# Images stage of a fused token, attention and expert kernel: second token tile ahead of the values, weighting ahead of the decay, patches' rests ahead of the power

## Chip, cores and metric

The kernel runs on one core of a Trainium2 chip. The metric is the time of one execution on the device in microseconds, the median of a few runs. A core has TensorE (PE in the profile; PEld is its weight load), VectorE (DVE), ScalarE (ACT), GpSimd (POOL) and SyncE (SP, which here only issues transfers). Each engine works through its own list of instructions in order and waits on semaphores that the others raise.

## The reference, cut to what matters

Sixteen images pass through one layer. Tokens come from patches, text is put behind them, attention has a decay in place of a softmax, and a mixture of 128 experts (6 chosen for each token) and a shared expert follow.

```
tokens = patches @ W.T + b;  h = concat([cls, tokens]) + pos_embed;  h = concat([h, txt])   # 325 rows x 192 per image
y1 = layernorm(h);  q, k, v = split(y1 @ W_qkv + b_qkv)
h  = h + ((q @ k.T) / sqrt(192) * decay_mask) @ v
y2 = layernorm(h);  sig = sigmoid(y2 @ Wg.T)
chosen = the 6 largest of sig + e_bias;  w = sig[chosen] / sum * 2.5
out = h + sum over chosen experts of w * expert(y2)  + shared_expert(y2)
```

## The kernel before, in words

The program has an images stage (up to about 240 us of the span) and then the shared expert and the experts. The images stage is a software pipeline over the images: step `n` finishes image `n` (second normalisation, logits, choice of experts for image `n - 1`), does the attention of image `n + 1` and makes the token rows of image `n + 2`. Steps 0 and 1 are written out, steps 2 to 13 are hardware loops, and the last two images are written out together with the start of the shared expert. Every engine has its own function `step(n)`, and the order inside it is put down by hand.

Large products keep float32 accuracy by splitting an operand into a high part (ScalarE copies it to fp32r) and a rest (VectorE or GpSimd subtracts the high part): `hi` and `lo` in the names. An image has 325 rows: two tiles of 128 and one of 69.

In one step the work around the change is this.

- **TensorE** (`step`, L1228): transposes of y1 of image n+1 (`turn`, L1167 and L1170); first token tile of image n+2 (`tokens(n+2, 0)`, L1152, 12 matmuls); `query(n+1)` (L1182, ten matmuls); `value(n+1)` (L1131, 15 matmuls); second token tile (`tokens(n+2, 1)`, L1147 to L1149, 18 matmuls from image 4 on, which wait for the patches' rests `p_lo`); `running_counts(n-1)` (L1229); `score(n+1)` (L1201); transposes of y2 of image n; `attend(n+1)` (L1212), which waits for the decayed scores; `logits(n)` (L1131 again), which waits for the split y2.
- **VectorE** (`step`, L1667): `residual` (L1586, L1588), its statistics (L1537) and their aggregation (L1543), `split_turned` of y1 (L1548, L1551), `choose` for image n-1 (`choices`, `best_of`, `chosen_of`, L1612 to L1634), `query_lo` (L1598, L1600), `token_rows` (L1573, which waits for the second token tile) with statistics and aggregation, `decay` (L1606), `count_full` (L1663), `chosen_weights` (L1648), `split_lo` of y2 (L1556, L1557), `weight_sums` (L1654, L1658), and in most steps a piece of the shared weights' split (L1721, L1727).
- **ScalarE**: `turned` (L818), `patch_hi` (L880), `query_hi` (L842 to L845), y2 (L836), `values`, `counts`, `split_hi` (L825, L826), y1 (L836), `weights`, `sigmoid`.
- **GpSimd** (`step`): `rstd_pool(n2, n)` (L679 to L684: two small operations, a power, a product), `patch_low(n+2)` (L719), `text_rows(n+2)` (L714), `rstd_pool(n1, n+2)`.
- **SyncE**: stores of image n, loads for image n+3 (patches after the second token tile of n+2, text after its token rows).

The matmuls that end a stretch raise a semaphore: the last of the second token tile raises `tok_mm`, the last of `value` raises `v_mm` (ScalarE copies the values out behind it), the last of `attend` raises `pv_mm` (VectorE's residual waits for it).

Of the kernel before, what the change touches and what calls it, by code (L numbers as in the profile page):

```python
# [98 lines left out]
def wait_apart(eng, passed, *waits):  # L99


    for sem, v in waits:
        if not isinstance(v, int) or v > 0:
            eng.wait_ge(sem, v)
            eng.sem_inc(passed, 1)


def by_turns(n):

    return bass.ds((n % 2) * 3, 3)  # L110


def build(nc, xp, txt, wtok, wgu, wdn, wsg, wsu, wsd, w_first, c_base, c_late,
# [5 lines left out]
    with ExitStack() as ctx:  # L119
# [103 lines left out]
        n1, n2 = norm  # L223
# [278 lines left out]
        with nc.Block() as block:  # L502
# [171 lines left out]
            def rstd_pool(pool, c, n):  # L674

                wait_apart(pool, passed, (c["s_mv"], n + 1))
                if isinstance(n, int) and n == 1:
                    wait_apart(pool, passed, (c["s_rstd"], n))
                pool.tensor_scalar(c["ve"][:, :], c["mv"][:, :, 1], EPS, None, ALU.add)  # L679
                pool.tensor_scalar(c["below"][:, :], c["mv"][:, :, 0], -1.0, None, ALU.mult).then_inc(c["s_ve"], 1)  # L680
                wait_apart(pool, passed, (c["s_ve"], n + 1), (c["s_y"], n))
                pool.tensor_tensor(c["rstd"][:, :], c["ve"][:, :], half_neg[:, :], ALU.pow).then_inc(c["s_pow"], 1)
                wait_apart(pool, passed, (c["s_pow"], n + 1))
                pool.tensor_tensor(c["shift"][:, :], c["below"][:, :], c["rstd"][:, :], ALU.mult).then_inc(c["s_rstd"], 1)  # L684

            @block.gpsimd
            def _(pool):
# [29 lines left out]
                def patch_low(n):  # L717
                    pool.wait_ge(p_hi_ready, n - SPLIT_FROM + 1)
                    pool.tensor_tensor(p_lo[:, :, :], patches[:, :, 128:128 + REST], p_hi[:, :, :].bitcast(F32),  # L719
                                       ALU.subtract).then_inc(p_split, 1)  # L720

                def step(n):
                    begun = isinstance(n, int) and n == 0
                    if begun:
                        text_rows(n + 2)
                    rstd_pool(pool, n2, n)
                    if not isinstance(n, int) or SPLIT_FROM <= n + 2 < B:
                        patch_low(n + 2)
                    if not isinstance(n, int) or n < B - 2:
                        if not begun:  # L730
                            text_rows(n + 2)
                        rstd_pool(pool, n1, n + 2)
# [392 lines left out]
            def _(pe):  # L1125
# [106 lines left out]
                def step(n):  # L1232
                    more = not isinstance(n, int) or n < B - 1
                    ahead = not isinstance(n, int) or n < B - 2
                    if more:
                        turn(n1, n + 1)
                    begun = isinstance(n, int) and n == 0
                    if ahead:
                        tokens(n + 2, 1 if begun else 0)
                    if more:  # L1240
                        query(n + 1)
                        value(n + 1)
                    if ahead and not begun:
                        tokens(n + 2, 1)
                    if not isinstance(n, int) or n > 0:
                        running_counts(n - 1)
                    if more:
                        score(n + 1)
                    turn(n2, n)
                    if more:  # L1250
                        attend(n + 1)
                    logits(n)
# [148 lines left out]
                last = B - 1  # L1401
# [118 lines left out]
            def _(dve):  # L1520
# [14 lines left out]
                def stats(c, h, n):  # L1535
                    for t in range(3):
                        ins = dve.bn_stats(c["stats"][0:TL[t], t, :], h[0:TL[t], t, :])  # L1537
                    ins.then_inc(c["s_stats"], 1)
                    wait_apart(dve, passed, (c["s_stats"], n + 1))
                    if isinstance(n, int) and n == 1:  # L1540
                        dve.wait_ge(c["s_ve"], n)
                    for t in range(3):
                        ins = dve.bn_aggr(c["mv"][0:TL[t], t, :], c["stats"][0:TL[t], t, :])  # L1543
                    ins.then_inc(c["s_mv"], 1)
# [15 lines left out]
                def token_rows(n):  # L1560
                    dve.wait_ge(tok_mm, n + 1)
                    if isinstance(n, int) and n == 0:
                        dve.wait_ge(t1_in, 16)
                        for t in range(2):
                            ins = dve.tensor_tensor(h0[:, t, :], tok_0_ps[t], addend[:, t, :], ALU.add)
                        ins.then_inc(h0_ready, 1)
                    elif isinstance(n, int) and n == 1:
                        dve.wait_ge(t1_1_in, 16)
                        dve.tensor_tensor(h0[:, 3, :], tok_ps[:, 0:D], addend[:, 0, :], ALU.add)
                        dve.tensor_tensor(h0[:, 4, :], tok_ps[:, D:2 * D], addend_1[:, :], ALU.add).then_inc(h0_ready, 1)  # L1570
                    else:
                        dve.wait_ge(t1_in, 16 * n)
                        dve.tensor_tensor(h0[:, bass.ds((n % 2) * 3, 2), :],  # L1573
                                          tok_ps[:, 0:2 * D].rearrange("p (t c) -> p t c", t=2), addend[:, :, :],
                                          ALU.add).then_inc(h0_ready, 1)
                    if isinstance(n, int) and n < 2:
                        dve.wait_ge(text_in[n], 16)

                    wait_apart(dve, passed, (h0_ready, n + 1), (h0_txt, n - 1))
                    stats(n1, h0[:, by_turns(n), :], n)  # L1580

                def residual(n):
                    dve.wait_ge(pv_mm, n + 1)
# [8 lines left out]
                def residual_stats(n):  # L1592
                    dve.wait_ge(h1_ready, n + 1)
                    stats(n2, h1, n)

                def query_lo(n):
                    dve.wait_ge(q_hi_ready, 2 * n + 1)
                    dve.tensor_tensor(qA_lo[:, :], qA_ps, qA_hi[:, :].bitcast(F32), ALU.subtract).then_inc(q_lo_ready, 1)  # L1598
                    dve.wait_ge(q_hi_ready, 2 * n + 2)
                    dve.tensor_tensor(qB_lo[0:DB, :], qB_ps, qB_hi[0:DB, :].bitcast(F32), ALU.subtract).then_inc(q_lo_ready, 1)  # L1600

# [35 lines left out]
                def choose(n):  # L1637
                    choices(n)
                    best_of(n)
                    chosen_of(n)  # L1640
# [25 lines left out]
                def step(n, shared=None):  # L1666
                    ahead = not isinstance(n, int) or n < B - 2  # L1667
                    more = not isinstance(n, int) or n < B - 1
                    behind = not isinstance(n, int) or n > 0
                    residual(n)  # L1670
                    residual_stats(n)
                    if more:
                        split_turned(n + 1)
                    if behind:
                        choose(n - 1)
                    else:
                        token_rows(n + 2)
                    if more:
                        query_lo(n + 1)
                    if ahead and behind:  # L1680
                        token_rows(n + 2)
                    if more:
                        decay(n + 1)
                    if behind:
                        count_full(n - 1)
                        chosen_weights(n - 1)
                    split_lo(n)
                    if behind:
                        weight_sums(n - 1)
                    if shared is not None:  # L1690
                        shared()

                dve.wait_ge(pool_set, 2)
                token_rows(0)
                dve.wait_ge(wv_in, 16)
                dve.tensor_tensor(raw_v, raw_v, last_v, ALU.subtract).then_inc(v_raw_set, 1)
                dve.wait_ge(v_hi_set, 1)
# [4 lines left out]
                                            ALU.subtract)  # L1702
                ins.then_inc(qv_lo_set, 1)
                token_rows(1)
                split_turned(0)
                query_lo(0)
                dve.wait_ge(late_in, 16)
                decay(0)
                dve.wait_ge(cum_in, 16)
# [157 lines left out]
                _, width, tiles = AHEAD[0]  # L1867
                residual(last - 1)
                residual_stats(last - 1)
                split_turned(last)  # L1870
                choose(last - 2)
                query_lo(last)
                decay(last)
                count_full(last - 2)
                chosen_weights(last - 2)
# [1 line left out]
                weight_sums(last - 2)  # L1877
                residual(last)
                residual_stats(last)
                choices(last - 1)  # L1880
                best_of(last - 1)
                s_mul(0, width, 0, PACKED)
# [262 lines left out]
```

## Time and profile before

| | |
|---|---|
| median of 3 runs (lowest to highest) | 663.7 us (662.99 to 664.05) |
| profiled execution, its own time | 663.42 us |
| its span, from the first to the last instruction | 661.5 us |
| granted TensorE clock, mean | 0.997 |
| PE busy | 643.8 us (97%) |
| DVE busy | 507.8 us (77%) |
| ACT busy | 373.7 us (56%) |
| POOL busy | 227.0 us (34%) |

The time of an execution is a little longer than its span, since starting and ending the program lies around the span. A busy time counts each instruction from its start to its end. Matmuls are pipelined, so their ends overlap the next one's start: on TensorE, the distance from one group's start to the next one's start tells more than the sum of durations. In the timeline a bracket behind a row is the engine's idle time just ahead of it and what ended it.

### The profile page before, as it was taken

What the parts mean: (1) busy time and instruction counts of PE and PEld (TensorE: products, weight loads), DVE (VectorE), ACT (ScalarE), POOL (GpSimd) and SP (SyncE); (2) the same over time, 40 slices, a digit from 0 to 9 for tenths busy, and PEclk for the clock granted to TensorE, in tenths of its full rate; (3) what the DMA queues carried; (4) which work ended last, traced back from release to release, by engine and by line L of the source; (5) the groups of instructions that cost most, each with busy time, mean ns of one, the idle gap of its engine ahead of it and who ended that gap; (6) DMA issues with size and microseconds to landing.
All of it is one profiled execution on the core that took longest, in us unless ns stands there. A gap on an engine that the chain in (4) does not pass through costs nothing.

```text
span 661.5 us, 17464 instructions
## 1 busy us (share of the span) xinstructions
PE 643.8 (97%) x4877; PEld 618.5 (93%) x4878; DVE 507.8 (77%) x1553; ACT 373.7 (56%) x893; POOL 227.0 (34%) x326
## 2 busy tenths in 40 slices
PE   8999999999999999989999999999999999999997
PEld 7999889999899888879999999999999999999997
DVE  2668888888888888585878787878787878686863
ACT  1466666666566676454646464646464646464643
POOL 3222333433423310122343434343434343434340
PEclk9999999999999999999999999999999999999999
DMA  8364544535544222622435353545454544444452
GB/s 245 109 189 149 162 136 146 162 122 153 166 140 143 94 94 58 175 48 53 113 87 140 80 135 84 130 95 122 102 111 114 109 116 106 117 106 117 106 121 56
DMA packets 75045, 79.54 MB, mean 120 GB/s; under 512 B 6490, under 2 KB 66794, under 8 KB 75019
## 3 DMA queue, kind: packets, MB, share of 16 engines
q1 hardware_dynamic: 61498, 64.55, 32.2%
q0 software_dynamic: 11760, 12.31, 12.3%
q10 hardware_dynamic: 1760, 2.39, 1.2%
q8 instruction: 10, 0.16, 0.1%
q14 instruction: 17, 0.13, 0.1%
HBM read 51.91 MB, written 19.32 MB: 108 GB/s over the span
## 4 chain that ended last, share of the span: by engine, by line
PE 74%; DVE 11%; issue 5%; DMA 5%; SPq 2%; ACT 1%; POOL 1%; DVEq 1%; POOLq 0%; ACTq 0%
PE bank L1354 22%; PE bank L1319 12%; PE bank L1371 7%; PE bank L1131 6%; PE bank L1152 5%; PE bank L1182 3%; PE bank L1372 3%; PE bank L1333 2%; DVE stats L1537 2%; PE bank L1334 2%; PE bank L1335 2%; DMA h<-txt 2%; DMA down_w<-wdn 1%; DVE h L1573 1%; DVE w_raw L1648 1%
## 5 line engine op out<-in xcount | busy, mean ns | idle before, releaser
L1839 DVE TENSOR_TENSOR s_inter<-s_gate,bank 128x384 f32<-128x384 f32 (+1 forms) x112 | 60.2, 538 | 43.1 <-PE bank L1354 35.0
L1371 PE MATMUL bank<-s_dn,s_in_hi 128*128 128x384 f32 (+1 forms) x287 | 87.7, 367 | 1.0 <-DVE s_in_lo L1847 1.0
L968 ACT ACTIVATE s_gate<-bank 128x384 f32<-128x384 f32 (+1 forms) x112 | 53.2, 477 | 57.6 <-PE bank L1354 57.1
L764 POOL DMA_INDIRECT result<-y_rows,put_idx x40 | 66.5, 1662 | 55.9 <-DVE y_rows L1826 40.2
L1354 PE MATMUL bank<-all_hiA,s_hi 128*128 (+4 forms) x210 | 73.8, 351 | 2.1 <-DVE s_inter L1839 2.1
L1372 PE MATMUL bank<-s_dn,s_in_lo 128*128 128x192 f32 (+1 forms) x287 | 72.1, 251 | 0.0
L1354 PE MATMUL bank<-all_B,s_hi 128*128 (+4 forms) x210 | 70.2, 334 | 0.0
L1354 PE MATMUL bank<-all_B,s_lo 128*128 (+4 forms) x210 | 70.2, 334 | 0.0
L1354 PE MATMUL bank<-all_loA,s_hi 128*128 (+4 forms) x210 | 70.0, 333 | 0.0
L1354 PE MATMUL bank<-all_hiA,s_lo 128*128 (+4 forms) x210 | 69.8, 332 | 0.0
L960 ACT ACTIVATE gate<-bank 116x192 f32<-116x192 f32 x80 | 26.5, 331 | 66.7 <-PE bank L1319 66.5
L836 ACT ACTIVATE y<-h,shift,rstd 128x192 f32<-128x192 f32 (+4 forms) x96 | 45.6, 538 | 25.4 <-POOL shift L684 25.0
L1371 PEld LDWEIGHTS bank<-s_dn,s_in_hi 128*128 128x128 f32 (+1 forms) x287 | 53.8, 188 | 2.2 <-DVE s_in_lo L1847 1.8
L679 POOL TENSOR_SCALAR ve<-mv 128x3 f32<-128x3 f32 x32 | 7.9, 246 | 139.4 <-DVE mv L1543 139.4
L1372 PEld LDWEIGHTS bank<-s_dn,s_in_lo 128*128 128x128 f32 (+1 forms) x287 | 54.5, 190 | 0.0
L754 POOL DMA_INDIRECT x_rows<-yw_rows,get_idx x46 | 44.1, 959 | 27.3 <-POOL get_idx L750 20.3
L1847 DVE TENSOR_TENSOR s_in_lo<-s_inter,s_in_hi 128x384 fp32r<-128x384 f32 (+1 forms) x98 | 52.6, 537 | 0.7 <-ACT s_in_hi L976 0.6
L976 ACT ACTIVATE s_in_hi<-s_inter 128x384 fp32r<-128x384 f32 (+1 forms) x98 | 49.5, 505 | 3.4 <-DVE s_inter L1839 3.4
L1802 DVE TENSOR_TENSOR gu_lo<-raw_gu,gu_hi 128x928 fp32r<-128x928 f32 x42 | 46.9, 1117 | 1.0 <-ACT gu_hi L942 1.0
L1333 PE MATMUL bank<-down_hi,inter_hi 116*96 116x192 f32 x160 | 42.5, 266 | 0.0
L1319 PE MATMUL bank<-x_st,gu_lo 128*116 128x192 f32 x160 | 42.4, 265 | 0.0
L1319 PE MATMUL bank<-x_loA,gu_hi 128*116 128x192 f32 x160 | 42.4, 265 | 0.0
(242 smaller groups left out, 2154.6 us busy)
## 6 DMA issues: line engine op xcount, KB each, us to landing
raw_gu<-wgu SPq DMA_DIRECT2D x22, 464.0 KB, 3.6
raw_gu<-wgu SPq DMA_DIRECT2D x44, 232.0 KB, 5.0
patches<-xp SPq DMA_DIRECT2D x14, 588.0 KB, 4.4
down_w<-wdn SPq DMA_DIRECT2D x22, 348.0 KB
result<-s_rows POOLq DMA_DIRECT2D x12, 288.0 KB, 7.0
result<-h SPq DMA_DIRECT2D x16, 192.0 KB
yw_rows<-y SPq DMA_DIRECT2D x16, 192.0 KB
all_hiA<-y_hiA SPq DMA_DIRECT2D x16, 162.5 KB, 2.6
```

The lines of the kernel that those rows point to most:

```text
L764: pool.indirect_dma_start(acc[:, :], bass.IndirectOffsetOnAxis(ap=put_idx[:, h:h + 1], axis=0), y_rows[:, h, :], None, compute_op=ALU.add) ...
L836: ins = act.activation(c["y"][0:r, t, 0:cols], h[0:r, t, 0:cols], ACT.Identity, bias=c["shift"][0:r, t:t + 1], scale=c["rstd"][0:r, t:t + 1])
L968: act.activation(s_gate[m % 2][0:r, 0:width], up_banks(m, alone)[0][0:r, 0:width], ACT.Silu).then_inc(s_gate_ready, 1)
L976: act.activation(s_in_hi[:, m, 0:width], s_inter[m % 2][:, 0:width], ACT.Copy).then_inc(s_hi_ready, 1)
L1319: mm = pe.matmul(ps, w, x[:, :], start=i == 0, stop=i == 4)
L1333: pe.matmul(ps, inter_hi[:, m, rows], w_hi[:, m, :], start=m == 0, stop=False)
L1354: mm = pe.matmul(ps[0:r, 0:width], w, x, start=i == 0, stop=i == 4)
L1371: pe.matmul(bank[0:r, 0:2 * D], s_in_hi[:, m, rows], s_dn[:, m, :], start=m == 0, stop=False)
L1372: pe.matmul(bank[0:r, 0:D], s_in_lo[:, m, rows], s_dn[:, m, 0:D], start=False, stop=False)
L1802: dve.tensor_tensor(gu_lo[n % 2][:, h, :], raw_gu[n % 2][:, h, :], gu_hi[n % 2][:, h, :].bitcast(F32), ALU.subtract).then_inc(gu_split, 1)
L1839: dve.tensor_tensor(s_inter[m % 2][0:r, 0:width], s_gate[m % 2][0:r, 0:width], up, ALU.mult).then_inc(s_inter_ready, 1)
L1847: dve.tensor_tensor(lo_part, s_inter[m % 2][0:r, 0:width], hi_part.bitcast(F32), ALU.subtract).then_inc(s_lo_ready, 1)
```

## The change

On TensorE the second token tile of image n+2 goes ahead of `value(n+1)`. On GpSimd `patch_low(n+2)` goes ahead of `rstd_pool(n2, n)`. On VectorE the aggregation is taken out of `stats` into `aggr`, `token_rows` gives its statistics to `token_stats`, `query_lo` is cut into two, and the step is put into another order: the aggregation behind `split_turned`, the first half of the queries' rest ahead of `chosen_of`, the token rows ahead of the second half, then the token statistics, the weighting ahead of the decay, `split_lo` right behind the decay, and `count_full` behind `split_lo`. No instruction is added or taken away. The written-out calls before the loop and after it keep their order.

```diff
 # GpSimd, step
-                    rstd_pool(pool, n2, n)
                     if not isinstance(n, int) or SPLIT_FROM <= n + 2 < B:
                         patch_low(n + 2)
+                    rstd_pool(pool, n2, n)
 # TensorE, step
                     if more:
                         query(n + 1)
-                        value(n + 1)
                     if ahead and not begun:
                         tokens(n + 2, 1)
+                    if more:
+                        value(n + 1)
 # VectorE, stats is cut in two
                     ins.then_inc(c["s_stats"], 1)
+
+                def aggr(c, n):
                     wait_apart(dve, passed, (c["s_stats"], n + 1))
 ...
+                def token_stats(n):
                     wait_apart(dve, passed, (h0_ready, n + 1), (h0_txt, n - 1))
                     stats(n1, h0[:, by_turns(n), :], n)
+                    aggr(n1, n)
 # VectorE, step
                     residual_stats(n)
                     if more:
                         split_turned(n + 1)
+                    aggr(n2, n)
                     if behind:
-                        choose(n - 1)
+                        choices(n - 1)
+                        best_of(n - 1)
                     else:
                         token_rows(n + 2)
+                        token_stats(n + 2)
                     if more:
-                        query_lo(n + 1)
+                        query_lo_A(n + 1)
+                    if behind:
+                        chosen_of(n - 1)
+                        if ahead:
+                            token_rows(n + 2)
+                    if more:
+                        query_lo_B(n + 1)
                     if ahead and behind:
-                        token_rows(n + 2)
+                        token_stats(n + 2)
+                    if behind:
+                        chosen_weights(n - 1)
                     if more:
                         decay(n + 1)
+                    split_lo(n)
                     if behind:
                         count_full(n - 1)
-                        chosen_weights(n - 1)
-                    split_lo(n)
-                    if behind:
                         weight_sums(n - 1)
```

## Rows read from the trace of the kernel before

**Rows 1.** Windows from logits to logits; us, busy (instructions) by engine, clock, DMA.

```profile
97.12:111.31 14.19, 13.80 (x112) 12.85 (x112) 11.94 (x49) 9.09 (x24) 4.95 (x10) 1.00 0.43 137
...
153.94:167.88 13.94, 13.80 (x113) 12.86 (x113) 11.94 (x49) 9.14 (x26) 5.03 (x10) 1.00 0.53 162
...
sum 169.96, PE 165.36 PEld 154.23 DVE 143.65 ACT 108.81 POOL 59.08; mean PE 13.78 PEld 12.85 DVE 11.97 ACT 9.07 POOL 4.92
```

**Rows 2.** Chain that ended last, in order of time: start us, us, what.

```profile
110.77 0.50 DVE y_B L1557
...
111.31 1.64 PE bank L1131 x15
```

**Rows 3.** Timeline of PE, one step: start us, us, engine line op, count, idle before.

```profile
97.12 0.33 PE L1131 MATMUL bank<-g_hi,y_hiA 128*128 128x128 f32 x1
...
98.77 0.50 PE L1167 MATMUL bank<-ident,y 128*128 128x128 f32 x3
...
99.39 2.16 PE L1152 MATMUL bank<-w_tok,patches 128*128 128x192 f32 x12
101.25 0.45 PE L1182 MATMUL bank<-y_hiA,qv_hi 128*128 128x326 f32 x1
...
102.87 0.25 PE L1131 MATMUL bank<-qv_hi,y_hiA 128*128 128x192 f32 x1
...
104.40 0.25 PE L1147 MATMUL bank<-wt_hi,p_hi 128*70 128x192 f32 x1
...
106.00 0.43 PE L1229 MATMUL bank<-cum,chosen 128*128 128x326 bf16 x3
106.26 0.40 PE L1201 MATMUL bank<-qA_hi,y_hiA 128*128 128x326 f32 x1
...
107.92 0.50 PE L1167 MATMUL bank<-ident,y 128*128 128x128 f32 x3
108.26 0.44 PE L1170 MATMUL bank<-ident,y 128*64 128x128 f32 x3
109.04 2.22 PE L1212 MATMUL bank<-v_sb,scores 128*128 128x192 f32 x12 [0.33 <-DVE scores L1606]
```

**Rows 4.** Timeline of PE behind the loop: an attend that waits for nothing, then logits.

```profile
235.27 2.16 PE L1212 MATMUL bank<-v_sb,scores 128*128 128x192 f32 x12
237.32 0.33 PE L1131 MATMUL bank<-g_hi,y_hiA 128*128 128x128 f32 x1
```

**Rows 5.** Timeline of DVE in the same step.

```profile
105.14 0.48 DVE L1600 TENSOR_TENSOR qB_lo<-bank,qB_hi 64x326 fp32r<-64x326 f32 x1
106.45 0.56 DVE L1573 TENSOR_TENSOR h<-bank,addend 128x384 f32 x1 [0.84 <-PE bank L1149]
107.27 0.88 DVE L1537 BATCH_NORM_STATS2 stats<-h 128x6 f32 x3 [0.26 <-DVE h L1573]
108.29 0.31 DVE L1543 BATCH_NORM_AGGREGATE mv<-stats 128x2 f32<-128x6 f32 x3
...
109.31 0.41 DVE L1663 SCALAR_TENSOR_TENSOR images_full<-late,room,images_full 128x192 f32<-128x192 f32 x1
109.63 0.28 DVE L1648 SCALAR_TENSOR_TENSOR w_raw<-sig,chosen 128x128 f32<-128x128 f32 x1
```

**Rows 6.** Timeline of ACT in the same step.

```profile
100.49 0.55 ACT L880 ACTIVATE p_hi<-patches 128x420 fp32r<-128x420 f32 x1
...
103.98 1.43 ACT L836 ACTIVATE y<-h,shift,rstd 128x192 f32<-128x192 f32 x3
...
109.17 0.42 ACT L826 ACTIVATE y_B<-bank 64x325 fp32r<-64x325 f32 x1
```

**Rows 7.** Timeline of POOL: rests and a power in this step, a power behind the loop.

```profile
102.96 1.02 POOL L719 TENSOR_TENSOR p_lo<-patches,p_hi 128x420 fp32r<-128x420 f32 x1
...
109.62 1.25 POOL L682 TENSOR_TENSOR rstd<-ve,half_neg 128x3 f32<-128x3 f32 x1 [0.28 <-POOL below L680]
...
240.98 0.88 POOL L682 TENSOR_TENSOR rstd<-ve,half_neg 128x3 f32<-128x3 f32 x1 [0.28 <-POOL below L680]
```

More of the change, by code:

```diff
@@ L1594, in residual_stats, with query_lo_A, query_lo_B @@
                     stats(n2, h1, n)
-                def query_lo(n):
+                def query_lo_A(n):
                     dve.wait_ge(q_hi_ready, 2 * n + 1)
                     dve.tensor_tensor(qA_lo[:, :], qA_ps, qA_hi[:, :].bitcast(F32), ALU.subtract).then_inc(q_lo_ready, 1)
+                def query_lo_B(n):
                     dve.wait_ge(q_hi_ready, 2 * n + 2)
@@ L1694, in _ @@
                 token_rows(0)
+                token_stats(0)
                 dve.wait_ge(wv_in, 16)
@@ L1704, in _ @@
                 token_rows(1)
+                token_stats(1)
                 split_turned(0)
-                query_lo(0)
+                query_lo_A(0)
+                query_lo_B(0)
                 dve.wait_ge(late_in, 16)
@@ L1869, in _ @@
                 residual_stats(last - 1)
+                aggr(n2, last - 1)
                 split_turned(last)
                 choose(last - 2)
-                query_lo(last)
+                query_lo_A(last)
+                query_lo_B(last)
                 decay(last)
@@ L1879, in _ @@
                 residual_stats(last)
+                aggr(n2, last)
                 choices(last - 1)
```

## The prediction

> **What bounds the kernel now.** I began with windows laid from one image's logits to the next one's. Twelve steps, from the logits of image 1 to those of image 13, took 169.96 us, 14.16 each [rows 1]; the change acts on these, on the two steps ahead of them, and on nothing behind them. TensorE is busy for 13.78 of the 14.16, which looks full, but a matmul's busy time overlaps the next one's. So I read its timeline by distances from start to start [rows 3]: logits 1.65 (97.12 to 98.77), transposes of y1 0.62, first token tile 1.86, queries 1.62, values 1.53, second token tile 1.60, counts 0.26, scores 1.66. The second transposes start at 107.92 and need 0.62, so the attend could start at 108.54. It starts at 109.04, 0.50 late. An attend that waits for nothing takes 2.05 to the next logits (235.27 to 237.32) [rows 4]; this one takes 2.27 (109.04 to 111.31). So a step holds about 0.72 us in which TensorE isn't given its work, where the idle bracket shows 0.33.
>
> Who is late is in the chain of waits: it leaves TensorE at the end of the second token tile, runs through VectorE, and comes back where the last split of y2 ends (111.27) and logits start 0.04 later [rows 2]. VectorE's timeline shows the same from its side [rows 5]: the second half of the queries' rest ends at 105.62, then it stands 0.84 for the second token tile, then again 0.26 between the token rows and their statistics, and 0.14 between statistics and aggregation. Everything that TensorE wants next (decayed scores, split y2) is queued behind these stops. One step shows that what this stretch loses comes back one for one: 13.94 instead of 14.2, with the same TensorE time of 13.80, where the step is written out and its addresses need no work [rows 1].
>
> **The change, part by part.** I count from the start of logits as 0, in steady state.
>
> *TensorE.* The tile starts at 1.65 + 0.62 + 1.86 + 1.62 = 5.75 instead of 7.28, and VectorE can start on it 2.05 after its first matmul, as now (104.40 to 106.45), so at 7.80 instead of 9.33. The values end 1.60 later, which costs nothing as long as ScalarE copies them before the attend at 11.42: they end at about 9.1, the copy follows at once. The floor of TensorE alone is the sum of the distances, 13.47 with the attend at 2.05.
>
> *GpSimd.* The rests need the patches' high part, which ScalarE ends at 101.04, 3.92 on my count [rows 6]; with 1.02 for the rests [rows 7] they are there at about 5.0, ahead of the tile at 5.75. Unmoved they would end at 103.98, or 6.86, and hold the tile for 1.1. The price is the second normalisation behind them on GpSimd. Its four instructions start when the rests end, at about 102.1 on this step's clock; the power is up to 1.25 [rows 7], and for the three small ones with their waits I estimate as much again, so ScalarE takes y2 at about 104.6 instead of 103.98, and y2 is there at 106.0, against transposes at 107.92 [rows 3, 6]. The cover is 1.9, so I cost it at nothing; with more than that gone, each further part of a us would be one in the step. The aggregation moved behind `split_turned` hides behind the rests in the same way. The token half of GpSimd's queue gets its aggregation earlier, not later.
>
> *VectorE.* The tile is ready at 7.80, about when VectorE gets there, so the 0.84 goes; the second half of the queries' rest fills the 0.26; the 0.14 behind the residual's statistics is filled by the split of y1. New is a risk: that half, which scores wait for, is queued behind the token rows (0.56). Three loops now bound a step.
> (a) TensorE alone: 13.47.
> (b) The y2 path: the second transposes start at 10.80 and end 0.78 later (107.92 to 108.70) at 11.58; ScalarE ends its second copy 0.89 after that (109.59); VectorE follows with 0.04 and two operations of 0.50, then 0.04 to logits: 13.55 [rows 2, 3, 6].
> (c) VectorE's own round: from the split's end (97.08, a step before 111.27) to the end of the queries' rest (105.62) it is 8.54 now; less 0.14, plus 0.32 for `count_full`, which comes to stand behind the split (109.31 to 109.63), plus 0.57 for the token rows ahead of the queries' rest: 9.29. Then scores 1.66, transposes 0.78, ScalarE 0.89, 0.04, split 1.00: 13.66 [rows 2, 3, 5, 6].
> The weighting put ahead of the decay (0.64: from 109.63 to the split's first operation at 110.27) is covered: with statistics 0.88, gap 0.14, aggregation 0.31 and this, the decay starts 1.97 after the queries' rest [rows 5], while the scores need 1.66, and the attend is free only 2.28 after it (1.66 + 0.62). `split_lo` then waits for ScalarE, not for VectorE.
>
> *Moved transfers.* SyncE's load of the next patches waits for the second token tile, its text for the token rows. Both go out some 1.5 earlier; no wait for a transfer stands in these rows, so no gain and no loss.
>
> **The sum.** (b) and (c) lie at 13.55 and 13.66; I take 13.6, since neighbouring VectorE operations overlap a little, which (c) doesn't count. Twelve steps at 14.16 - 13.60 = 0.56 give 6.7. The step ahead of the loop still has the long form of the second tile (12 float32 matmuls, about 2.0 as the first tile), so its floor is 0.4 higher: 0.1 gained. At the loop's end VectorE, which leads what follows, has `count_full` (0.32) still to do: 0.3 lost. Together -6.5. Behind the stage everything hangs on order, not on time, so the gain should pass to the end. The profiled execution took 663.42, 0.3 under the median of 663.7, so 656.9 in its terms and 657.2 in terms of the runs.
> Bounds: at best (a) alone, 12 x 0.69 = 8.3, about 655.4; at worst for this mechanism only the visible 0.33 comes back, 12 x 0.33 = 4.0 less 0.3, about 660.0.
>
> **A rule against it.** The rests move from beside VectorE's `match_replace` to beside the split of y1 and the choice. The power on GpSimd took 1.25 with the weighting beside it, which started 0.01 later and lost nothing that shows (0.28 for its first instruction), and 0.88 behind the loop [rows 5, 7]: GpSimd is the one that pays, some 0.4. So I add nothing to VectorE, and the rests have 0.7 to spare.
> The Trainium skill, SBUF — State Buffer, section "Who interferes with whom", states that a VectorE instruction with two SBUF inputs and a GpSimd instruction that reads SBUF hold a shared port against each other for the whole instruction, and that whichever came first blocks the other. By it a choice that arrives behind the rests' start would be held; the sum would then grow by up to the rests' length in each step, the third rival below. The trace agrees that something is shared, and so far GpSimd alone has lost by it.
>
> **Rivals.**
> 1. *The decay becomes the late one.* It now has the token statistics and the weighting ahead of it. My margin is 0.3 less the decay's own first piece. If VectorE comes 0.3 later than I think, because of loop edges or the token rows still waiting, the attend waits again and a step ends near 13.86 (14.19 less the visible 0.33): 660.2. For: three loops within 0.2. Against: the 0.84 and 0.26 are seen, and both are gone.
> 2. *Nothing.* Something that I don't see paces the loop, or the stop only changes place: about 663.7. For: TensorE's busy 13.8 of 14.2. Against: rows 4 and the step of 13.94.
> 3. *Slower.* GpSimd's rests hold the choice on VectorE for their whole 1.02. Then (c) becomes 13.6 + 1.02 = 14.6, 0.46 over now: 12 x 0.46 + 0.3 = 5.8, so 669.5. It decides from a hold of 0.56 per step on. For: the two are neighbours now. Against: a power and a weighting that started together cost VectorE nothing.
>
> **Chances and range.** Forecast 0.73, first rival 0.15, second 0.07, third 0.05. A measurement can tell about 0.2%, 1.3 us, from no change. The forecast and the first rival are faster by more: 0.88. The second is within it: 0.07. The third is slower: 0.05. The range reaches from loop (a)'s 655.4, rounded down for scatter, over the first rival: 655.2 to 660.6.
>
> **What would show it.** In the changed profile the windows should be 13.5 to 13.7; VectorE's idle ahead of the token rows gone; a new idle of about 0.6 ahead of `split_lo`, ended by ScalarE; the attend at about 2.05 and its idle near 0; the rests ahead of the tile. I'm wrong if the idle ahead of the attend stays at 0.3 or more, if scores wait for the queries' rest, if the second tile waits for the rests, or if the stretch behind the stage grows by what the stage gains.

## The result, and the profile after

The changed kernel took 654.05 us (median of 4 runs, 653.78 to 655.95) against 663.7 for the kernel before (median of 3; a fourth execution took 2635.14 and is left out): ratio 0.9862, 95% interval 0.9848 to 0.9877. That is faster, by a little under 1.4%, and 1.1 below the lower end of the stated range. The profiled execution took 654.27; its span is 652.4, 9.1 less than the one before.

The windows of the changed kernel, from logits to logits (columns as in [rows 1]): one step, and the twelve from image 1 to image 13.

```profile
94.78:108.27 13.49, 13.49 (x113) 12.85 (x112) 11.81 (x49) 9.39 (x25) 4.55 (x10) 1.00 0.46 144
...
54.17:216.15 161.98, 161.98 (x1346) 154.10 (x1345) 141.84 (x578) 111.92 (x289) 55.43 (x120) 1.00 0.48 147
```

Twelve steps take 161.98 where they took 169.96 [rows 1]: 13.5 a step, 8.0 saved where I forecast 6.7. TensorE is now shown busy for the whole of it. The experiments show that this still isn't its own pace.

TensorE's timeline of the changed kernel, the step that answers to [rows 3]; only the first matmul of each part is shown:

```profile
94.78 0.33 PE L1131 MATMUL bank<-g_hi,y_hiA 128*128 128x128 f32 x1
...
96.26 0.47 PE L1167 MATMUL bank<-ident,y 128*128 128x128 f32 x3
...
96.85 2.16 PE L1152 MATMUL bank<-w_tok,patches 128*128 128x192 f32 x12
98.72 0.45 PE L1182 MATMUL bank<-y_hiA,qv_hi 128*128 128x326 f32 x1
...
100.34 0.26 PE L1147 MATMUL bank<-wt_hi,p_hi 128*70 128x192 f32 x1
...
101.94 0.28 PE L1131 MATMUL bank<-qv_hi,y_hiA 128*128 128x192 f32 x1
...
103.51 0.43 PE L1229 MATMUL bank<-cum,chosen 128*128 128x326 bf16 x3
103.83 0.42 PE L1201 MATMUL bank<-qA_hi,y_hiA 128*128 128x326 f32 x1
...
105.51 0.50 PE L1167 MATMUL bank<-ident,y 128*128 128x128 f32 x3
105.85 0.44 PE L1170 MATMUL bank<-ident,y 128*64 128x128 f32 x3
106.14 2.18 PE L1212 MATMUL bank<-v_sb,scores 128*128 128x192 f32 x12
108.27 0.33 PE L1131 MATMUL bank<-g_hi,y_hiA 128*128 128x128 f32 x1
```

By distances: logits 1.48, transposes 0.59, first tile 1.87, queries 1.62, second tile 1.60, values 1.57, counts 0.32, scores 1.68, transposes 0.63, attend 2.13. The wait ahead of the attend is gone. The logits also became shorter, 1.48 instead of 1.65, though no idle stood there before. In the kernel before, ScalarE finished y1 at 98.64, and the transposes behind the logits began at 98.77: the 1.65 held a wait that has no bracket. ScalarE's row there:

```profile
97.22 1.42 ACT L836 ACTIVATE y<-h,shift,rstd 128x191 f32 x3 [1.82 <-POOL shift L684]
```

VectorE's timeline of the changed kernel, the same step, beside [rows 5]:

```profile
94.23 0.49 DVE L1560 TENSOR_TENSOR y_B<-bank,y_B 64x325 fp32r<-64x325 f32 x1
94.76 0.42 DVE L1671 SCALAR_TENSOR_TENSOR images_full<-late,room,images_full 128x192 f32<-128x192 f32 x1
...
98.99 0.31 DVE L1546 BATCH_NORM_AGGREGATE mv<-stats 128x2 f32<-128x6 f32 x3
99.22 0.55 DVE L1620 TENSOR_TENSOR choice<-sig,late 128x256 f32<-128x256 f32 x1
...
101.70 0.27 DVE L1635 MATCH_REPLACE8 left<-best,choice 69x130 f32<-69x130 f32 x1
101.89 0.48 DVE L1604 TENSOR_TENSOR qA_lo<-bank,qA_hi 128x326 fp32r<-128x326 f32 x1
102.30 0.41 DVE L1641 TENSOR_TENSOR chosen<-left,choice 128x256 bf16<-128x256 f32 x1
...
102.83 0.54 DVE L1576 TENSOR_TENSOR h<-bank,addend 128x384 f32 x1
103.30 0.48 DVE L1608 TENSOR_TENSOR qB_lo<-bank,qB_hi 64x326 fp32r<-64x326 f32 x1
103.70 0.86 DVE L1538 BATCH_NORM_STATS2 stats<-h 128x6 f32 x3
...
105.55 0.89 DVE L1614 TENSOR_TENSOR scores<-bank,late 128x325 f32<-128x325 f32 x3
107.21 0.50 DVE L1559 TENSOR_TENSOR y_loA<-bank,y_hiA 128x325 fp32r<-128x325 f32 x1 [0.78 <-ACT y_B L826]
107.73 0.49 DVE L1560 TENSOR_TENSOR y_B<-bank,y_B 64x325 fp32r<-64x325 f32 x1
```

The idle of 0.84 ahead of the token rows and the 0.26 behind them are gone, and a new one of 0.78 stands ahead of the last split, ended by ScalarE. From the split's end (94.72) to the end of the queries' rest (103.78) it is 9.06, and the scores start 0.05 after that. The next split ends at 108.22 and the logits start 0.05 later, so the attend's 2.13 still ends in a wait that has no bracket.

GpSimd's timeline of the changed kernel, rests and the power behind them, beside [rows 7]:

```profile
98.49 1.00 POOL L719 TENSOR_TENSOR p_lo<-patches,p_hi 128x420 fp32r<-128x420 f32 x1 [4.63 <-ACT p_hi L880]
...
100.45 0.88 POOL L682 TENSOR_TENSOR rstd<-ve,half_neg 128x3 f32<-128x3 f32 x1 [0.28 <-POOL below L680]
```

The rests run ahead of the tile. They also run beside the choice on VectorE, which starts at 99.22 and takes 0.55 here.

**Where the 9.1 lies.** The logits of image 0 start at 40.50 and 40.52; the step to image 1 gives 0.47, the next twelve 8.0, and the step to image 14 takes back 0.28 (12.73 to 13.01). The last logits come 8.15 earlier (246.42 to 238.27). The other 1.0 lies behind the stage, between VectorE's `order` and the first expert matmul, in instructions that the change doesn't touch; e12, e14 and e15 look at it.

### The profile page after: what moved, and what is told of

Same layout as the page of the kernel before. It is cut to its first block, busy times and chain, and to the rows that moved or that the text cites. A ratio compares the mean times of both kernels' runs of the same rounds, so it can differ in the third digit from the quotient of the medians.

```text
span 652.4 us, 17464 instructions
## 1 busy us (share of the span) xinstructions
PE 639.1 (98%) x4877; PEld 618.1 (95%) x4878; DVE 505.6 (77%) x1553; ACT 377.5 (58%) x893; POOL 223.6 (34%) x326
## 4 chain that ended last, share of the span: by engine, by line
PE 87%; DVE 5%; DMA 3%; issue 2%; ACT 1%; POOL 1%; ACTq 0%; DVEq 0%; POOLq 0%; SPq 0%
PE bank L1355 24%; PE bank L1320 12%; PE bank L1372 7%; PE bank L1131 6%; PE bank L1152 5%; PE bank L1212 4%; PE bank L1201 4%; PE bank L1373 3%; PE bank L1182 3%; PE bank L1334 2%; PE bank L1335 2%; PE bank L1336 2%; PE bank L1167 1%; PE bank L1170 1%; DMA base<-c_base 1%
## 5 line engine op out<-in xcount | busy, mean ns | idle before, releaser
L1320 PE MATMUL bank<-x_hiA,gu_lo 128*116 128x192 f32 x160 | 42.3, 264 | 0.0
```

What stands on the lines that cost most here:

```text
L1320: mm = pe.matmul(ps, w, x[:, :], start=i == 0, stop=i == 4)
```

## The experiments

Step stands for the distance between logits of neighbouring images in the loop, at the median. The kernel before has 14.20 and the changed one 13.49. The changed kernel has three parts, one for each engine's order, and the first four experiments take them apart. The ratios are all against the kernel before on the same chip.

**e1: TensorE's part alone.** 

> The kernel before with the second token tile ahead of the values on TensorE, and nothing else. Theory A (the tile's place, with its rests in time, makes the gain): the rests still end about 6.9 after the start of logits, the tile could start at 5.6, so TensorE stands about 1.2 ahead of it with the values queued behind; a step gets to about 14.7, 12 x 0.5 = 6 us slower, about 670. Theory B (VectorE's order makes the gain, TensorE's order is a small part): about 663, the tile comes 0.3 earlier and nothing else changes.

```diff
                         query(n + 1)
-                        value(n + 1)
                     if ahead and not begun:
                         tokens(n + 2, 1)
+                    if more:
+                        value(n + 1)
```

671.82, ratio 1.0102 (1.0046 to 1.0158), slower; step 14.8. The tile waits for the rests, as TensorE's timeline of e1 shows:

```profile
107.42 0.31 PE L1147 MATMUL bank<-wt_hi,p_hi 128*70 128x192 f32 x1 [1.18 <-POOL p_lo L719]
```

Over the steps it is 0.95 to 1.24, about the hold of 1.1 that the prediction gave for rests left in their place.

**e2: GpSimd's part alone.** 

> The kernel before with the rests ahead of the power on GpSimd, and nothing else. Both theories: no change, 663.7, a step of 14.15 to 14.2, since the tile has the values ahead of it and the rests were there in time; y2 comes later by under 1 us and its transposes don't wait for it.

```diff
-                    rstd_pool(pool, n2, n)
                     if not isinstance(n, int) or SPLIT_FROM <= n + 2 < B:
                         patch_low(n + 2)
+                    rstd_pool(pool, n2, n)
```

663.92, ratio 0.9991 (0.9961 to 1.0020): nothing, step 14.2. But the choice on VectorE took 0.97 in it (median of 9), 0.43 before. The old order hid that: VectorE stood 0.84 for the tile in the kernel before, and at most 0.4 for it here.

**e3: VectorE's part alone.** 

> The kernel before with VectorE's new order, TensorE and GpSimd as before. Theory A: the token rows now stand ahead of the second half of the queries' rest, and the tile comes at about 9.2 after logits, so scores wait for that half: a step of about 15.2, 12 us slower, about 676. Theory B: most of the gain, about 656 to 659.

 The diff is the shown one without its first two hunks. 679.96, ratio 1.0225 (1.0169 to 1.0281); step 15.6. TensorE stops twice in a step, as its timeline of e3 shows:

```profile
109.71 0.31 PE L1147 MATMUL bank<-wt_hi,p_hi 128*70 128x192 f32 x1 [0.74 <-POOL p_lo L719]
...
112.84 0.42 PE L1201 MATMUL bank<-qA_hi,y_hiA 128*128 128x326 f32 x1 [1.03 <-DVE qB_lo L1607]
```

The second stop is the one expected: token rows stand ahead of the queries' rest, and the tile is still behind the values. The first comes from the aggregation, which VectorE's new order puts behind the split of y1. GpSimd's power waits for it and the rests stand behind the power, so the rests start 7.0 after the logits, where they start at 5.9 in the kernel before.

**e4: TensorE's and GpSimd's parts, VectorE's order as before.** 

> The tile ahead of the values and the rests ahead of the power, VectorE in its old order. Theory A: the tile is there when VectorE has ended the queries' rest, the 0.84 is gone without any other order on VectorE, and a step is 13.4 to 13.5 as in the changed kernel: about 654, within 1 us of it. Theory B: the decay and the split of y2 still stand behind the token statistics and the weighting, a step of 13.8 to 14.0, 659 to 662.

 Both diffs above. 659.02, ratio 0.9914 (0.9888 to 0.9939); step 13.86. About half of the gain, so my first theory, that the tile's place carries it all, fell. The groups of the choice over nine steps (min/median/max in ns) tell why. First the changed kernel, then e4:

```profile
L1620 DVE TENSOR_TENSOR choice<-sig,late x9: 431/547/775, 85.7 to 193.7; 128x256 f32<-128x256 f32 x9
```

```profile
L1613 DVE TENSOR_TENSOR choice<-sig,late x9: 860/958/1048, 88.3 to 199.3; 128x256 f32<-128x256 f32 x9
```

In e4's timeline the rests run from 101.88 to 102.88 and the choice from 102.20 to 103.16. It ends 0.28 after the rests, as in the changed kernel (99.49 and 99.77). VectorE is held while GpSimd's rests run; e7 tests that.

**e7 and e8: less of the rests.** GpSimd computes the rests of one chunk of three, and the tile's matmuls read that one three times. Two thirds of the rests are left out; e7 is e4 with this, e8 the changed kernel with it.

```diff
-                    pool.tensor_tensor(p_lo[:, :, :], patches[:, :, 128:128 + REST], p_hi[:, :, :].bitcast(F32),
+                    pool.tensor_tensor(p_lo[:, 0, :], patches[:, 0, 128:128 + REST], p_hi[:, 0, :].bitcast(F32),
...
-                            mm = pe.matmul(ps, p_lo[:, c, :], wt_hi[:, c, :], start=False, stop=c == KC - 1)
+                            mm = pe.matmul(ps, p_lo[:, 0, :], wt_hi[:, c, :], start=False, stop=c == KC - 1)
```

> e4 (TensorE's and GpSimd's parts alone) with GpSimd computing the patches' rests for one chunk of three, which the tile's matmuls then read three times: two thirds of the rests are left out, every other instruction stands. In e4 the choice on VectorE took 0.96 to 1.05 beside the rests, 0.43 before the change. Theory P (VectorE is held while GpSimd's rests run): the choice falls back to 0.43 to 0.6, the step from 13.86 to about 13.5, the time from 659.0 to near 654.7. Rival O (the stops at 0.26 and 0.14 pace e4, and the choice only fills time that would be waited): the step stays near 13.86, 659.0.

> The changed kernel with the same two thirds of the rests left out. Theory P: the choice, 0.55 to 0.67 in the changed kernel, falls to 0.43; VectorE's round is then shorter by 0.12 to 0.24, so the scores' wait of 0.06 goes and the loops of TensorE and of y2 pace on: 13.43, near 653.3. Rival: VectorE's round doesn't pace at all, 654.0. If it falls by 1.5 or more, VectorE's round was the bound and the hold its price.

The group of the choice in e7:

```profile
L1613 DVE TENSOR_TENSOR choice<-sig,late x9: 426/427/433, 87.7 to 195.7; 128x256 f32<-128x256 f32 x9
```

e7: step 13.50 (13.86 in e4), 656.38, ratio 0.9884 (0.9859 to 0.9909). e8: choice 0.39, step 13.42 (13.49), 655.11, ratio 0.9871 (0.9853 to 0.9890); by the median not to be told from the changed kernel, by the steps the expected 0.07. Shorter rests also bring forward what GpSimd has queued behind them, but that isn't what shortens the step: in e4 already, ScalarE is through with y2 and waits for TensorE's values.

```profile
107.00 0.49 ACT L849 ACTIVATE v_sb<-bank 128x384 f32<-128x384 f32 x1 [0.37 <-PE bank L1131]
```

So without the hold VectorE's old order reaches 13.50, level with the changed kernel. In e8 scores no longer wait, the second transposes start 10.66 after the logits, and the step ends with the split of y2: loop (b). What VectorE's new order brings is mostly that it takes the choice further out of the rests' way.

**e5: `count_full` ahead of the last split again**, in the changed kernel.

```diff
+                    if behind:
+                        count_full(n - 1)
                     split_lo(n)
                     if behind:
-                        count_full(n - 1)
                         weight_sums(n - 1)
```

> The changed kernel with `count_full` ahead of the last split again. In the changed kernel's step scores wait 0.06 for the queries' rest, which ends VectorE's round. Theory C (three loops stand level at 13.49, VectorE's round one of them): taking 0.32 out of that round ends the wait of the scores, a step comes to about 13.43, and the 0.33 that the loop's end gave back comes home: -1.0 in all, near 653.0. Rival T (TensorE alone paces the step, the waits that show are not real): only the loop's end, -0.3, near 653.7. Rival S (the last split comes later by the 0.32 because ScalarE's copy is there sooner than I read): +0.3 a step, near 657.

654.47, ratio 0.9868 (0.9846 to 0.9891). The loop's end came home (13.01 to 12.68), the step stayed at 13.50: neither theory as I had put it. `count_full` did leave the round, and the choice, which starts 4.18 after the logits instead of 4.44, takes 0.81 instead of 0.55. Its group in e5:

```profile
L1620 DVE TENSOR_TENSOR choice<-sig,late x9: 761/808/814, 85.5 to 193.4; 128x256 f32<-128x256 f32 x9
```

In all these kernels a choice that starts 0.24 to 0.86 after the rests did ends 0.28 or 0.29 after their end, whenever it started. So the changed kernel has a loop that I hadn't listed: from logits to the rests' end 4.71, the choice 0.28, on to the end of the queries' rest 4.01, 0.05, scores 1.68, ScalarE's second copy 1.70 after the second transposes' start, split 1.01, 0.05: 13.49.

**e6: e5, and the split of y2 starts on its first half as soon as ScalarE has copied that.**

```diff
-                    act.activation(n2["hiA"][:, 0:S], n2["bankA"][:, 0:S], ACT.Copy)
+                    act.activation(n2["hiA"][:, 0:S], n2["bankA"][:, 0:S], ACT.Copy).then_inc(y2_hiA_ready, 1)
...
-                    dve.wait_ge(n2["s_hi"], n + 1)
+                    dve.wait_ge(y2_hiA_ready, n + 1)
                     dve.tensor_tensor(n2["loA"][:, 0:S], n2["bankA"][:, 0:S], n2["hiA"][:, 0:S].bitcast(F32), ALU.subtract)
+                    dve.wait_ge(n2["s_hi"], n + 1)
```

> As e5, and the split of y2 starts on its first half when ScalarE's first copy is done (a semaphore more), not after both. Theory C: both waits that the changed kernel's step still shows go (0.06 ahead of the scores, 0.08 ahead of the logits), so a step comes to TensorE's own 13.35, 12 x 0.14 = 1.7, and 0.3 from the loop's end: -2.0, near 652.1. Rival T: as e5, near 653.7, the step stays at 13.49.

651.34, ratio 0.9810 (0.9795 to 0.9825): faster than either kernel, and the best whole version here. The step is 13.27, below the 13.35 that I had taken for TensorE's own.

**e16: e6 with two thirds of the rests left out.** 

> e6 with two thirds of the patches' rests left out (one chunk's rests computed, read three times), so that the choice is not held. Theory P (VectorE's round, lengthened by the hold, paces e6): the step falls from 13.27 to 13.1 to 13.2, 649.5 to 650.5. Rival T (TensorE alone paces e6): step 13.27, 651.3.

 The diff is that of e7. 649.82, ratio 0.9800 (0.9772 to 0.9829), step 13.15. TensorE's timeline of e16, the last parts of one step and the logits behind them:

```profile
93.60 0.36 PE L1132 MATMUL bank<-g_hi,y_hiA 128*128 128x128 f32 x1
...
95.11 0.47 PE L1168 MATMUL bank<-ident,y 128*128 128x128 f32 x3
...
104.61 0.44 PE L1171 MATMUL bank<-ident,y 128*64 128x128 f32 x3
104.89 2.16 PE L1213 MATMUL bank<-v_sb,scores 128*128 128x192 f32 x12
106.75 0.36 PE L1132 MATMUL bank<-g_hi,y_hiA 128*128 128x128 f32 x1
```

Logits take 1.51 here and the attend 1.86, where the prediction had 1.65 and 2.05. The first tile, twelve matmuls of the same width, takes 1.86 as well (99.39 to 101.25 in [rows 3]), so the attend now runs at its own pace.

**e9, e10, e11: the rests behind the choice, nothing left out.** The second tile runs its matmuls on the high part first, so that the rests may come later. e9 is the changed kernel with this, e10 is e6, e11 is e4.

```diff
                 def patch_low(n):
                     pool.wait_ge(p_hi_ready, n - SPLIT_FROM + 1)
+                    pool.wait_ge(choice_ready, n - 2)
...
-                        pe.wait_ge(p_split, n - SPLIT_FROM + 1)
+                        pe.wait_ge(p_hi_ready, n - SPLIT_FROM + 1)
...
                             pe.matmul(ps, p_hi[:, c, :], wt_lo[:, c, :], start=False, stop=False)
+                        pe.wait_ge(p_split, n - SPLIT_FROM + 1)
+                        for c in range(KC):
                             mm = pe.matmul(ps, p_lo[:, c, :], wt_hi[:, c, :], start=False, stop=c == KC - 1)
```

> The changed kernel whole, nothing left out: GpSimd's rests wait for the choice to be done, and the second tile runs its eight matmuls on the high part first, its four on the rests last, so that the rests may come 0.7 later. Theory P (the choice is held while the rests run): the choice falls to 0.39 to 0.43 and the step to e8's 13.42: 12 x 0.07 = 0.8 off the changed kernel's 654.05, near 653.2. Rival W (the tile now waits for the rests): an idle in the middle of the second tile, step over 13.49, 654 or more.

> e6 (`count_full` ahead of the last split, split of y2 on its first half early) with the rests behind the choice as in e9. In e6 the choice took 0.81 and the scores still came 0.05 behind the queries' rest. Theory P: VectorE's round is 0.38 shorter, scores no longer wait, TensorE alone paces: step from 13.27 to about 13.20, 651.34 to about 650.5. Rival T: e6 stands at TensorE's own floor already, step 13.27, 651.3. Rival W: the tile waits for the rests, step over 13.3.

> e4 (TensorE's and GpSimd's parts alone, VectorE's order as before) with the rests behind the choice as in e9; nothing left out. Theory P: the choice from 0.96 to 0.43, step from 13.86 to e7's 13.5, 659.0 to about 655.5: the half of the gain that needed VectorE's new order comes back with the old one. Rival W: the tile waits for the rests, step 13.8 or more, 658 or more.

All three missed. The choice fell to 0.39, 0.39 and 0.43 as expected, but the steps were 13.98, 13.42 and 13.90 (660.24, 652.93 and 660.11; ratios 0.9959, 0.9838 and 0.9938), each longer than in the kernel that it started from. In e9 it isn't the tile that waits. TensorE's and then ScalarE's timeline of e9, a step that begins at 97.74:

```profile
108.94 0.47 PE L1170 MATMUL bank<-ident,y 128*128 128x128 f32 x3 [0.38 <-ACT room L876]
```

```profile
106.22 1.43 ACT L837 ACTIVATE y<-h,shift,rstd 128x192 f32<-128x192 f32 x3 [1.84 <-POOL shift L684]
107.55 0.47 ACT L850 ACTIVATE v_sb<-bank 128x384 f32<-128x384 f32 x1
...
108.55 0.25 ACT L876 ACTIVATE room<-bank,room 128x1 f32 x1
```

GpSimd's rests start 1.49 later than in the changed kernel (5.20 after the logits instead of 3.71), so does all behind them, and ScalarE takes y2 at 8.48 after the logits instead of 7.03. Queued behind y2 on ScalarE are the values' copies, the counts and `room`, and the second transposes wait for `room`. e10 and e11 lose by the same wait: in e10 scores take 1.94 to the second transposes instead of 1.66 (e16), and these start 0.14 behind `room` as in e9; in e11 TensorE's idle there is up to 0.4.

**e13: TensorE's and VectorE's parts without GpSimd's.** 

> The changed kernel with GpSimd's rests behind the power again (TensorE's and VectorE's parts, not GpSimd's). Theory: the rests end about 2 later, after the second normalisation, and the tile, now ahead of the values, waits for them: step from 13.49 to 15.2 to 15.6, 675 to 680, slower than before. Rival (the rests have slack enough behind the power, GpSimd's part carries nothing, as e2 alone showed no gain): step 13.5 to 14.0, 654 to 660. My prediction priced the hold at 1.1 a step: 14.6, 667.

 The diff is e2's, undone in the changed kernel. 696.85, ratio 1.0513 (1.0484 to 1.0541): much slower than any theory, with steps of 16.0 to 17.6. TensorE's timeline of e13 and its windows around that wait (the last three columns are granted clock, DMA share and GB/s):

```profile
111.56 0.43 PE L1147 MATMUL bank<-wt_hi,p_hi 128*70 128x192 f32 x1 [2.27 <-POOL p_lo L719]
```

```profile
109.29:111.56 2.27, 0.00 (x1) 0.00 (x1) 2.05 (x10) 1.77 (x5) 2.09 (x4) 1.00 0.04 14
111.56:113.00 1.44, 1.44 (x9) 1.44 (x10) 0.57 (x2) 0.52 (x2) 0.43 (x1) 0.51 0.00 0
113.00:114.50 1.50, 1.50 (x11) 1.50 (x10) 0.00 (x0) 0.00 (x0) 0.00 (x0) 0.50 0.00 0
114.50:116.00 1.50, 1.50 (x14) 1.50 (x13) 0.99 (x3) 0.00 (x0) 0.00 (x0) 0.83 0.00 0
```

The tile waits 2.27 here and 2.04 to 2.43 over the steps. That is twice e1's hold, since the rests start 7.0 after the logits as in e3, 1.1 later than in e1. What I hadn't expected is the clock behind it: 0.50, the lower of the two levels (1.2 of 2.4 GHz), until it rises again within 114.50 to 116.00. The tile's 18 matmuls take 2.95 instead of 1.60. In the four steps of about 16.0, one of them from 70.16 to 86.12 with a wait of 2.35, the clock stayed at 1.00; in the other eight it fell, and they took 17.2 to 17.6. So GpSimd's part, worth nothing by itself, decides the sign of the other two together.

**e12, e14, e15: the changed kernel once more, the kernel before twice more.** 

> The changed kernel once more, for the stretches that the change doesn't touch: the time up to the first logits (40.2 to 43.1 in the profiles so far) and the time behind the last logits (414.1 to 415.6). Theory: both are scatter of transfers, so this profile falls anywhere in them, steps are 13.49 again to 0.02, median 653.5 to 655.5. Rival: the change itself shortens the stretch behind the stage, so 414.1 again to 0.1.

> The kernel before, looked at again, for the stretch behind the stage. Theory (scatter of a transfer): last logits to first expert matmul anywhere in 54.2 to 55.3, steps 14.2 again. Rival (the change shortens it): 55.2 again.

> As e14, a third look. Theory: the three looks differ by some tenths of a us in that stretch. Rival: all three within 0.1 of 55.24.

The steps repeat to 0.02 (13.49 and 14.20). e12's median is 654.19 against 663.41 on the same chip, ratio 0.9864 (0.9842 to 0.9887). From the last logits to `order` it is 13.03 to 13.06 in all eighteen profiles. To the first expert matmul it is 54.23 to 55.31: 55.24, 54.28 and 54.98 in the three profiles of the kernel before, 54.23 and 54.61 in the two of the changed one. Within that stretch ScalarE waits for a transfer of expert weights (`down_w`), 4.7, 3.8 and 4.3 in the first three and 3.5 and 4.0 in the other two, so its length goes with the transfer. It overlaps between the two kernels: the 1.0 behind the stage in the first pair of profiles is about as much as one kernel shows by itself (0.96 in the kernel before).

## Why the prediction was too high, point by point

**The step that failed** is the size of a step after the change: 13.60 in the sum, taken from loops (b) and (c), measured 13.49. Twelve times 0.11 is 1.3 of the 1.7 that the stage gained more than forecast; 0.4 more came from the step ahead of the loop. The floor under the range failed with it: the range's lower end was loop (a), TensorE alone, at 13.47, and e16 shows TensorE at 13.15. At 13.15 the same working gives 12 x 1.01 = 12.1, a lower end of 651.6. That the step came out at 13.49, next to 13.47, is a coincidence: with TensorE's work unchanged e6 reaches 13.27. Together these sizes explain a stage that gains 8.2 instead of 6.5; the last 1.0 to 1.5, which carries the median below the range, they don't explain (see the sum below).

**The mechanism.** The stops went where the text said: no idle ahead of the token rows or between them and their statistics, no idle bracket ahead of the attend, the new idle of 0.78 ahead of the last split (about 0.6 forecast), rests ahead of the tile. The hold of rests left in place was priced at 1.1 and measured at 0.95 to 1.24 in e1, where VectorE's order is the old one; with the new one, which delays the rests' start, it is 2.04 to 2.43 (e13).

**Loop (a), 13.47, is the term that was mis-sized most**: TensorE alone is at most 13.15 (e16). I had read 1.65 for logits and 2.05 for an attend "that waits for nothing" [rows 3, 4]. Neither row carries an idle bracket, and both held a wait, for y1 and for the split of y2. VectorE's row beside [rows 4] ends at 237.27, and the logits start at 237.32:

```profile
236.78 0.49 DVE L1557 TENSOR_TENSOR y_B<-bank,y_B 64x325 fp32r<-64x325 f32 x1
```

The first tile in [rows 3] could have told me: it has twelve matmuls as the attend has, and 1.86.

**Loop (b), 13.55**, inherits part of that through its start at 10.80; e8, where it paces, has 10.66 there and a step of 13.42.

**Loop (c), 13.66, came to 13.50**, because VectorE's round is 9.06 and not 9.29. From 8.54 [rows 2, 5], distances from start to start in VectorE's two timelines give: 0.21 gone behind the residual's statistics (I took 0.14), 0.21 gone ahead of `chosen`, where the first half of the queries' rest now stands (I had not seen that gap), 0.47 for the token rows (I took 0.57), 0.33 for `count_full` as forecast, and 0.13 that the choice lost. And the choice's end hangs on the rests, as e5 shows, which no loop of mine had.

**The rule against the change.** I added nothing to VectorE. Against the same order with shorter rests its choice lost 0.16 at the median and 0.38 at most in the changed kernel (0.39 in e8), and 0.53 at the median in e4 (0.43 in e7). So the mechanism of the third rival was at work, at a small part of its price: its net cost is 0.07 a step in the changed kernel (e8), 0.36 in e4 (e7), 0.12 in e6 (e16). The Trainium skill, SBUF — State Buffer, "Who interferes with whom", says that a VectorE instruction with two SBUF inputs contends with a GpSimd instruction that reads SBUF. The trace agrees: the choice, which reads two SBUF tiles, ends 0.28 behind the rests when it meets them, and takes 0.39 when it doesn't (e9). I had let one pair that started together, where GpSimd paid, stand for all pairs.

**The second normalisation.** I costed its delay at nothing, with 1.9 of cover. In the changed kernel ScalarE takes y2 7.03 after the logits, 0.17 later than before, and nothing waits for it. But the cover is smaller than I said: 1.45 more costs e9 0.5 a step, because the values' copies and `room` stand behind y2 on ScalarE. I had measured the cover to the transposes' use of y2, not to that of what is queued behind it.

**The ends of the stage.** The loop's end gave back 0.28 (0.3 forecast), and e5 brings it home. The step ahead of the loop gave 0.47 instead of 0.1: its long tile takes 1.82, 0.22 above the second tile's 1.60 where I took 0.4, and it shares the shorter step.

**The sum.** 8.0 + 0.47 - 0.28 is 8.2 for the stage, where the prediction had 6.5. From the median of before that would be near 655.5, just inside the stated range. The measured medians differ by 9.7, and by 9.2 in e12. The remaining 1.0 to 1.5 isn't in any stretch that the change touches. Stretches that differ from one execution to the next by as much lie on both sides of the stage: the first logits start at 39.9 to 43.1 in the eighteen profiles, and from the last ones to the end it is 414.1 to 415.5. Nor is it clear of noise: the intervals of the two ratios allow 8.2 to 10.1 and 7.5 to 10.5. So I can't assign it, and it stays open.

## What to carry to other kernels

A busy TensorE without an idle bracket isn't TensorE at its own pace: compare the distance of the same part in several places, and take the shortest. A loop that has several lists of instructions can be bound by rounds across engines, and moving GpSimd work next to VectorE's two-input operations made a round of its own here, through the end of the GpSimd instruction. Parts of one change can be worthless or harmful alone (1.0102, 0.9991 and 1.0225 here) and good together, so price each with the others in place.

## What the runs showed of the hardware

TensorE's granted clock stayed at 1.00 through a wait of 0.95 to 1.24 in each step (e1). With one of 2.04 to 2.43 in each (e13) it fell to 0.50 behind the wait in eight of twelve steps, which then took 1.0 to 1.6 longer than the others. The length of the wait alone doesn't tell which: it stayed behind the longest, 2.43, and fell behind the shortest, 2.04. VectorE's choice took 0.39 to 0.43 without GpSimd's rests beside it and up to 1.05 when it started beside the whole rests of 1.00, while the split of y1, which has one input in PSUM, took 0.46 to 0.49 there.
